# Narrower score products for the first query tile of a banded attention

**Profile.** One profiled execution on the slowest core, in us unless ns is written; L12 is line 12 of the kernel. 1 busy time (PEld: TensorE's weight loads), 2 busy tenths in 40 slices (PEclk: granted clock), 3 DMA queues, 4 the chain that ended last, 5 costly groups with the idle time before them and its releaser, 6 DMA issues.

```text
span 940.0 us, 19767 instructions
## 1 busy us (share of the span) xinstructions
PE 898.0 (96%) x5588; PEld 719.5 (77%) x5588; DVE 575.0 (61%) x1896; ACT 512.1 (54%) x1596; POOL 379.8 (40%) x382
## 2 busy tenths in 40 slices
PE   4568999999999999999999999999999999999998
PEld 2447878878787888878787887878787787878766
DVE  3366847557584756757475674847567474756643
ACT  2376646646464664646466564646657455565621
POOL 1233444425344442534444353444435343444412
PEclk9568999999999999999999999999999999999999
DMA  5344012040301204030220403022030402113000
GB/s 178 81 144 119 12 51 61 15 96 14 78 17 51 59 14 95 14 84 11 57 52 15 94 14 91 12 56 45 26 84 14 95 11 58 40 27 83 12 12 23
DMA packets 28772, 49.77 MB, mean 53 GB/s; under 512 B 7520, under 2 KB 14688, under 8 KB 28748
## 3 DMA queue, kind: packets, MB, share of 16 engines
q1 hardware_dynamic: 27660, 48.17, 20.2%
q0 software_dynamic: 1088, 1.31, 0.9%
HBM read 9.60 MB, written 8.39 MB: 19 GB/s over the span
## 4 chain that ended last, share of the span: by engine, by line
PE 92%; ACT 2%; DVE 2%; SPq 1%; issue 1%; DMA 1%; POOL 0%; ACTq 0%; DVEq 0%; POOLq 0%
PE ps_vec L1084 19%; PE ps_acc L1125 19%; PE ps_t L1009 9%; PE ps_acc L1096 9%; PE ps_vec L1050 9%; PE ps_s L1000 8%; PE ps_o L1028 4%; PE ps_vec L940 3%; PE ps_vec L1042 2%; PE ps_o L1064 2%; PE ps_turn L940 2%; PE ps_o L1115 1%; PE ps_turn L1115 1%; PE ps_turn L1028 1%; DMA q_stack<-q_l 1%
## 5 line engine op out<-in xcount | busy, mean ns | idle before, releaser
L372 POOL TENSOR_TENSOR work<-work,row_inv 128x768 f32<-128x768 f32 x128 | 188.4, 1472 | 192.4 <-DVE row_inv L710 192.3
L498 ACT COPY work<-ps_t 128x512 f32<-128x512 f32 x192 | 113.6, 592 | 90.2 <-PE ps_t L1009 89.0
L487 ACT ACTIVATE work<-ps_s,row_min 128x128 f32<-128x128 f32 x256 | 94.3, 368 | 117.1 <-PE ps_t L1009 66.3
L700 DVE CUSTOM_DVE_ANT_0 ps_s<-ps_s,mask 128x128 f32<-128x128 f32 x256 | 74.3, 290 | 109.8 <-PE ps_s L1000 106.3
L1009 PE MATMUL ps_t<-ident,work 128*128 128x128 f32 x768 | 120.1, 280 | 5.9 <-ACT work L498 3.9
L1000 PE MATMUL ps_s<-k_stack,q_stack 96*128 96x256 f32 x512 | 113.7, 309 | 12.3 <-ACT work L489 7.3
L1000 PEld LDWEIGHTS ps_s<-k_stack,q_stack 96*128 96x128 f32 x512 | 89.7, 196 | 42.1 <-ACT work L489 14.4
L489 ACT ACTIVATE work<-ps_s,row_min 128x256 f32<-128x256 f32 x256 | 120.4, 470 | 0.0
L703 DVE CUSTOM_DVE_ANT_0 ps_s<-ps_s,mask 128x256 f32<-128x256 f32 x256 | 118.7, 464 | 0.0
L394 POOL TENSOR_TENSOR shared_a<-route,v_sum 128x1024 f32<-128x1024 f32 x32 | 61.9, 1935 | 125.1 <-DVE v_sum L767 125.1
L1009 PEld LDWEIGHTS ps_t<-ident,work 128*128 128x128 f32 x768 | 93.3, 143 | 24.3 <-issue 7.3
(11 more groups left out here) (151 smaller groups left out, 1979.4 us busy)
## 6 DMA issues: line engine op xcount, KB each, us to landing
q_stack<-q_h SPq DMA_DIRECT2D x128, 128.0 KB, 2.4
q_stack<-q_l SPq DMA_DIRECT2D x64, 128.0 KB, 2.4
out<-shared_a SPq DMA_DIRECT2D x32, 256.0 KB, 2.0
k_stack<-k_h SPq DMA_DIRECT2D x128, 32.0 KB, 1.8
shared_a<-a_t SPq DMA_DIRECT2D x2, 1024.0 KB, 6.2
k_stack<-k_l SPq DMA_DIRECT2D x64, 32.0 KB, 1.9
shared_a<-b_t SPq DMA_DIRECT2D x2, 1024.0 KB, 5.4
work<-w_q SPq DMA_DIRECT2D x1, 1024.0 KB, 5.6
```

What stands on the lines that cost most here:

```text
L372: nc.gpsimd.tensor_tensor(pair, pair, scale.unsqueeze(3).broadcast_to([P, 2, 3, P]), ALU.mult).then_inc(norm_ready, 1)
L487: nc.scalar.activation(expo[:, g, 0:P], ps_s[:, h % 2, 0:P], ACT.Exp, scale=-1.0, bias=row_min[:, c, g, 0:1], accum_out=row_sum[:, c, g, 0:1])
L498: nc.scalar.copy(dst.rearrange("p g q -> p (g q)"), ps_t[:, :]).then_inc(prob_ready, 1)
L700: nc.vector.tensor_tensor_reduce(out=ps_s[:, h % 2, 0:P], in0=ps_s[:, h % 2, 0:P], in1=mask[:, P:S], scale=1.0, scalar=LARGEST, op0=ALU.ad ...
```

**Old kernel.**

| quantity | value |
|---|---|
| median of the runs | 942.58 us |
| the profiled execution, its own time | 941.79 us |
| span of the profiled execution | 940.0 us |
| mean granted TensorE clock | 0.974 of full speed |
| TensorE matmul busy | 898.0 us (96%) |
| TensorE weight load busy (overlaps) | 719.5 us (77%) |
| VectorE busy | 575.0 us (61%) |
| ScalarE busy | 512.1 us (54%) |
| GpSimd busy | 379.8 us (40%) |
| share of TensorE in the chain that ended last | 92% (score products 8%) |

**Computes.**

```python
q = (hidden_states @ Wq).reshape(B, S, NUM_HEADS, D).transpose(0, 2, 1, 3)   # S = 256, D = 32
k = (hidden_states @ Wk).reshape(B, S, KV_HEADS, D).transpose(0, 2, 1, 3)
window = (j <= i) & (j >= i - WINDOW)                                         # WINDOW = 256
scores = jnp.einsum('bhqd,bhkd->bhqk', q, k) * (1.0 / math.sqrt(D))
scores = jnp.where((j > i)[None, None], -jnp.inf, scores)
w = jax.nn.softmax(scores, axis=-1)
out = jnp.einsum('bhqk,bhkd->bhqd', w, v)
```

**Patch.** The score product of query tile t takes the first (t + 1) x 128 keys. For t = 0 that is 128 columns in place of 256; for t = 1 it stays 256. The columns 128 to 255 of the bank are no longer written.

```diff
                 for t in range(TT):
-                    mm = nc.tensor.matmul(ps_s[:, h % 2, t * S:(t + 1) * S], q_stack[0:STACK, c, g, t, :],
-                                          k_stack[0:STACK, c, :], start=True, stop=True)
+
+                    n = (t + 1) * P
+                    mm = nc.tensor.matmul(ps_s[:, h % 2, t * S:t * S + n], q_stack[0:STACK, c, g, t, :],
+                                          k_stack[0:STACK, c, 0:n], start=True, stop=True)
                 mm.then_inc(s_done, 1)
```

**After the run.** About level: a run takes 0.19% less time than it did.

The changed kernel takes 941.09 us (median of 13 runs, 940.26 to 941.74) against 942.89 us for the kernel before in the same comparison. The ratio is 0.9981, with a 95% interval of 0.9972 to 0.9990: 1.8 us less, give or take 0.9. One of the 13 runs of the kernel before took 2236.81 us, a stray value that moves its median little. The forecast was 970 us with a range from 938 to 974.

The account below looks back on a forecast made before the run. The prediction took TensorE to bound the kernel. 256 narrowed score products at 0.232 instead of 0.118 us add 29 us, summed as 942.6 + 28, about 971 us; predicted 970, range 938 to 974.

Parts of the forecast that it names:

- TensorE bounds the kernel there, and the other engines do not matter: Between 400 and 500 us TensorE is busy 99.88 of 100 us, so score-product changes go almost whole into the end.
- The fast fp32r rate is lost at 128 columns, the product costs 0.232 us, the kernel 971: Narrowed score product pays about four times 0.45 ns a column, 0.232 instead of 0.118 us; 29 us over 256; slower 0.55.
- the sixteen value products of the forecast: Plain fp32 value products, four side by side, taking 0.79 us, some 2.1 ns a column; evidence that narrow products might be dear.
- The weight load sets the floor, 2 us gained, 940.5 us: Each score product's 128x128 weight load limits it: pair 0.236 to 0.228 us, gain 2 us at most; no separate chance.
- The narrow product streams at 0.45 ns a column and the neighbour's load hides, 928 to 935 us: Strongest rival: 128-column score product takes 0.059 us, its neighbour's weight load hidden, up to 15 us less; faster overall had 0.22.

**Why the prediction was wrong.**

**The main cause of the measured outcome.** Halving the first score product's columns freed 0.06 us of streaming on TensorE, and the loading of the following product's weights took nearly all of it back. A load of 128 weight columns needs about 0.11 us after the product ahead has started, a stream of 256 columns 0.118, one of 128 only 0.06. In a full queue a pair of score products went from 0.24 to 0.23 us, behind a wait of TensorE from 0.35 to 0.34. By the prices of the parts a pair falls from 0.236 to 0.228 us, and 256 pairs give an estimate of 256 x 0.008 = 2 us; 1.8 us were measured (942.89 to 941.09, ratio 0.9981, interval 0.9972 to 0.9990). With the load of the second score product cut to 64 columns, which leaves out the scores of 64 queries, the pair took 0.06 + 0.12 = 0.18 us and the kernel 933.2 us. With the same cut behind a 256-column product it took 943.0 us, as before the change.

**TensorE bounds the kernel there, and the other engines do not matter: right for this change.** It is busy 99.88 us of 100 between 400 and 500 us before and 99.85 after, at full granted clock. With a gain five times as large it no longer held in full, as told below.

**The fast fp32r rate is lost at 128 columns, the product costs 0.232 us, the kernel 971: this step failed.** It rested on no row. It was carried over from the high price of the plain fp32 value products, about 2.1 ns a column, to a type whose rate at this width no trace had. In the runs a 128-column product with a short load behind it takes 0.06 us, and the starts of a 64-column one and the next product lie 0.03 apart, both 0.45 to 0.5 ns a column, near the 0.45 at 256 and 512. The slow path that had more than half of the chance did not exist at these widths. The trace before held a sign that the two types are handled differently: the program issues 512 value products and the trace has 1024 records of them, two for each, while the 512 score products have 512 records. So the sixteen value products of the forecast were eight, with two records each. (The term is 256 x 0.114 = 29 us, and the sum added 28; nothing hangs on it.) The measured 941.09 us lies in the stated range of 938 to 974 only because the range also took in the rival of the weight load; the forecast was 28 us slower, and the kernel became 1.8 us faster.

**The weight load sets the floor, 2 us gained, 940.5 us: the case that came true, and it had been ranked too low.** It was read from four transposes of 128 columns in 0.44 us. That number is an upper bound for a load, since the transposes themselves might be what took so long; the six projection products of 256 columns in 0.71 us, each with a load of its own, gave 0.118 as another upper bound. Neither shows the load as the limit, but together with one product's length of 0.06 us at the wide products' rate they made a floor more likely than a jump to four times the price. The trace before also had the load's own price, behind a wait, where no product holds the loads up:

```profile
507.13 0.30 PEld L1000 LDWEIGHTS ps_s<-k_stack,q_stack 96*128 96x128 f32 x2 [0.28 <-ACT work L489]
```

Two loads take 0.30 us to the last end and one takes 0.19, so they start 0.11 us apart, ahead of 256-column products. The Trainium skill, "TensorE: Matmul & The Clock Gate", section "LDWEIGHTS (loading the stationary operand)", puts a load at its number of columns divided by 1.2, in ns, whatever the contraction depth; worked out, that is an estimate of 107 ns for 128 columns and 53 for 64. The starts of the loads in these runs agree, 0.10 to 0.11 us and 0.06.

**The narrow product streams at 0.45 ns a column and the neighbour's load hides, 928 to 935 us: half right.** The rate was right, but the load does not hide behind 128 columns. Only with that load halved as well did the kernel reach this region, at 933.2 us, and it gave 9 us of the 13 that the rows of a pair promise. Part of the missing time is a wait that grew: the feed-forward's weight loads waited 7.7 us in all for VectorE's normalization where the same form with full loads waits 5.2, 2.5 us more.

**What stays open.** How the 1.8 us split between pairs and chance is not settled. The same products written as two calls, with the score banks cleared once, took 942.8 us, with a ratio of 0.9998 (0.9989 to 1.0008). The clearing accounts for about 1.1 us at the start, where TensorE's first wait grew from 9.0 to 10.1 us; the remaining half a microsecond is within the intervals. That 64 columns stream at the same rate is read from starts alone (0.03 us between them): no kernel was run in which a 64-column product had a short load behind it.

**What to carry to other kernels.**

For fp32r products that each load their own weights, as here: price a product in a full queue by the longer of its own stream and the weight load of the product behind it. By an estimate from these figures the break lies near 240 columns (0.11 us at 0.45 ns a column) when every product loads 128 weight columns, so cutting a product below that width saves nothing unless the next load is cut too: from 128 to 64 columns nothing was gained (942.8 and 943.3 us in the same form). A gain on the engine that bounds the kernel arrives whole only while the others keep ahead of it: of 13 us, 9 arrived, and one wait for VectorE took 2.5. When two readings of a price differ several times over and no row has the operation at that size, look first for the rows that bound it (here the distances between load starts), and do not carry over the rate of another type.

**What the runs showed of the hardware that was not expected.**

- fp32r products stay at 0.45 to 0.5 ns a column down to 64 columns: 0.03 us for 64 (from the starts alone), 0.06 for 128, 0.118 for 256, 0.232 for 512.
- A plain fp32 value product leaves two matmul records in the trace (1024 for 512 products), an fp32r score product one (512 for 512).
- A weight load runs beside the product ahead of it on the full array, but only from that product's start on (in the kernel after, product and next load both start at 508.60). Loads of 128 columns start 0.10 to 0.11 us apart at best, loads of 64 columns leave after 0.06.
- Behind a wait the first load of a pair is bare: halving it brought those pairs from 0.34 us to 0.29 and the kernel about 3.5 us, although the same cut did nothing in a full queue.
- Clearing two PSUM banks once at the start, 0.9 us on VectorE, lengthened TensorE's first wait by 1.1 us, more than half of what the whole change was worth.
